# Chunks of four rows, two issuing queues and extra products in the selection of a DLRM tower

### What does this kernel compute?

```python
e = jnp.stack([tbl_f[ids[:, f]] for f in range(32)], axis=1)   # 1024 x 32 x 64; tables of 1000 to 125000 rows
idx_i, idx_j = np.triu_indices(32, k=1)                        # 496 pairs of fields
left = jnp.einsum('bpd,pde->bpe', e[:, idx_i], W)              # W: 496 x 64 x 64
z = jnp.sum(left * e[:, idx_j], axis=-1)
h = jnp.concatenate([z, dense_ctx], axis=1)                    # 1024 x 512
h = jnp.maximum(h @ W_top1 + b_top1, 0.0)                      # 512 x 512
h = jnp.maximum(h @ W_top2 + b_top2, 0.0)                      # 512 x 256
y = h @ W_top3                                                 # 256 x 1
```

### What does the change do?

A chunk is now 4 rows. Each of 125 partitions still holds 8 rows of a table, as two groups of 4; the one-hot matrix is made for both groups, in three operations of two fields instead of one of four and one of two, and TensorE adds two products of 256 columns in PSUM where it made one of 512. VectorE multiplies 4 rows by the mask, then adds the upper two to the lower two and those two to each other, where a reduce summed 8. The 112-partition part of each table is issued by SyncE and the 13-partition part by ScalarE ahead of its other loads; before, SyncE issued both. TensorE gets a product of 512 columns whose result nobody reads (`fill`) right after the identity is made, and one ahead of the first step of blocks 13, 12, 11, 10 and 9.

```diff
@@ -25,10 +25,11 @@
 assert ROWS == PART and FEATURES == KT * PART
 
 PICKED = 6
-CHUNK, CHUNKS = 8, 125
-SHIFT = 3
+CHUNK, CHUNKS, SHIFT = 4, 250, 2
+GROUPS = 2
+HOLDERS = CHUNKS // GROUPS
 SPLIT = 112
-SPREAD_FIRST = 4
+FILL_BLOCKS = (13, 12, 11, 10, 9)
 PAUSED, PAUSE = 23, 470
 RING = 3
 PROD_RING = 8
@@ -121,6 +122,9 @@
     return next(s for s, step in enumerate(STEPS) if step.block == m)
 
 
+FILL_STEPS = [first_step(m) for m in FILL_BLOCKS]
+
+
 def last_step_of_tile(k):
 
     return max(s for s, step in enumerate(STEPS) if any(PART * k <= c < PART * (k + 1) for c in step.columns()))
@@ -172,15 +176,15 @@
         def sem(name):
             return ctx.enter_context(nc.semaphore(name))
 
-        assert all(tables[f].shape[0] == CHUNK * CHUNKS for f in range(FIRST_PICKED, FIELDS)) and CHUNK == 1 << SHIFT
+        assert all(tables[f].shape[0] == CHUNK * CHUNKS for f in range(FIRST_PICKED, FIELDS)) and CHUNK == 4 == 1 << SHIFT
         ids_sb = sb("ids_sb", [PART, FIELDS], INT32)
         parts = sb("parts", [PART, 2, PICKED], INT32)
         parts_f = sb("parts_f", [PART, 2, PICKED])
-        chunk_of = sb("chunk_of", [PART, 1])
+        chunk_of = sb("chunk_of", [PART, GROUPS])
         place_of = sb("place_of", [PART, CHUNK])
         mask = sb("mask", [PART, PICKED, CHUNK])
-        whole = sb("whole", [PART, PICKED, CHUNK * DIM])
-        hot = sb("hot", [PART, PICKED, ROWS])
+        whole = sb("whole", [PART, PICKED, GROUPS, CHUNK * DIM])
+        hot = sb("hot", [PART, PICKED, GROUPS, ROWS])
         rows = sb("rows", [PART, FIELDS, DIM])
 
         x_stat = sb("x_stat", [PART, BLOCKS, ROWS])
@@ -209,13 +213,14 @@
         y_bank = TILE_USE[0] % TURN_BANKS
         y_acc = turned[0:1, 1 - y_bank, 0, :]
 
-        spread = [turned[0:CHUNKS, 0, :, :], turned[0:CHUNKS, 1, 0:PICKED - SPREAD_FIRST, :]]
+        last_bank = left[:, 2, 1, :, :].rearrange("p n e -> p (n e)").rearrange("p (n b) -> p n b", b=ROWS)
+        spread = [bank[0:HOLDERS, 0:2, :] for bank in (turned[:, 0, :, :], turned[:, 1, :, :], last_bank)]
 
         ids_in, ids_split, ids_cast = sem("ids_in"), sem("ids_split"), sem("ids_cast")
         chunk_numbers, place_numbers = sem("chunk_numbers"), sem("place_numbers")
         whole_in = [sem(f"whole_in{n}") for n in range(PICKED)]
         spread_ready, hot_made, mask_made = sem("spread_ready"), sem("hot_made"), sem("mask_made")
-        found_ready, masked, picked = sem("found_ready"), sem("masked"), sem("picked")
+        found_ready, masked, halved_pick, picked = sem("found_ready"), sem("masked"), sem("halved_pick"), sem("picked")
         fields_in = [sem(f"fields_in{m}") for m in range(FIRST_PICKED // 2)]
         w_in = [sem(f"w_in{n}") for n in range(len(W_LOADS))]
         w1_in, w2_in, w3_in = sem("w1_in"), sem("w2_in"), sem("w3_in")
@@ -229,6 +234,10 @@
         h2_relu = [sem(f"h2_relu{t}") for t in range(O2)]
         y_added, y_ready, y_out = sem("y_added"), sem("y_ready"), sem("y_out")
 
+        def table(n):
+
+            return tables[FIRST_PICKED + n].rearrange("(r g q) d -> r g (q d)", g=GROUPS, q=CHUNK)
+
         def dve_sums(s):
 
             return sum(t <= s for t in DVE_SUMS)
@@ -239,9 +248,7 @@
         def _(sp):
             sp.dma_start(ids_sb[:, :], ids).then_inc(ids_in, 16)
             for n in PICK_ORDER:
-                table = tables[FIRST_PICKED + n].rearrange("(r q) d -> r (q d)", q=CHUNK)
-                sp.dma_start(whole[0:SPLIT, n, :], table[0:SPLIT, :]).then_inc(whole_in[n], 16)
-                sp.dma_start(whole[SPLIT:CHUNKS, n, :], table[SPLIT:CHUNKS, :]).then_inc(whole_in[n], 16)
+                sp.dma_start(whole[0:SPLIT, n, :, :], table(n)[0:SPLIT, :, :]).then_inc(whole_in[n], 16)
             for n, (first, end) in enumerate(W_LOADS):
                 cols = slice(DIM * first, DIM * end)
                 sp.dma_start(w[:, cols], W[:, cols]).then_inc(w_in[n], 16)
@@ -257,7 +264,7 @@
             pool.wait_ge(ident_zeroed, 1)
             nc.gpsimd.affine_select(out=ident[:, :], in_=ident[:, :], compare_op=ALU.not_equal, fill=1.0,
                                     base=0, pattern=[[-1, PART]], channel_multiplier=1).then_inc(ident_made, 1)
-            nc.gpsimd.iota(chunk_of[:, :], pattern=[[0, 1]], base=0, channel_multiplier=1,
+            nc.gpsimd.iota(chunk_of[:, :], pattern=[[1, GROUPS]], base=0, channel_multiplier=GROUPS,
                            allow_small_or_imprecise_dtypes=True).then_inc(chunk_numbers, 1)
             nc.gpsimd.iota(place_of[:, :], pattern=[[1, CHUNK]], base=0, channel_multiplier=0,
                            allow_small_or_imprecise_dtypes=True).then_inc(place_numbers, 1)
@@ -318,22 +325,33 @@
                     if k == 0 and o % 2:
                         last.then_inc(h1_ready, 1)
 
+            def fill(bank):
+
+                nc.tensor.matmul(bank.rearrange("p n e -> p (n e)"), ident[:, :],
+                                 ident[:, :].unsqueeze(1).broadcast_to([PART, BANK // PART, PART]), start=True, stop=True)
+
             pe.wait_ge(ident_made, 1)
+            fill(left[:, 0, 0, :, :])
             pe.wait_ge(ids_cast, 1)
             for k, n in enumerate(PICK_ORDER):
-                nc.tensor.transpose(spread[k // SPREAD_FIRST][:, k % SPREAD_FIRST, :],
-                                    parts_f[:, 0, n:n + 1].broadcast_to([PART, CHUNKS]), ident[:, :]).then_inc(spread_ready, 1)
+                nc.tensor.transpose(spread[k // 2][:, k % 2, :], parts_f[:, 0, n:n + 1].broadcast_to([PART, HOLDERS]),
+                                    ident[:, :]).then_inc(spread_ready, 1)
             for k, n in enumerate(PICK_ORDER):
-                pe.wait_ge(hot_made, k // SPREAD_FIRST + 1)
+                pe.wait_ge(hot_made, k // 2 + 1)
                 pe.wait_ge(whole_in[n], 32)
-                nc.tensor.matmul(left[:, k // 2, k % 2, :, :].rearrange("p n e -> p (n e)"), hot[0:CHUNKS, k, :],
-                                 whole[0:CHUNKS, n, :], start=True, stop=True).then_inc(found_ready, 1)
+                for g in range(GROUPS):
+                    last = nc.tensor.matmul(left[:, k // 2, k % 2, 0:CHUNK, :].rearrange("p n e -> p (n e)"),
+                                            hot[0:HOLDERS, k, g, :], whole[0:HOLDERS, n, g, :],
+                                            start=(g == 0), stop=(g == GROUPS - 1))
+                last.then_inc(found_ready, 1)
             loads_seen = set()
             for s, step in enumerate(STEPS):
                 if s >= RING:
                     pe.wait_ge(prod_ready, s - RING + 1)
                 else:
                     pe.wait_ge(masked, s + 1)
+                if s in FILL_STEPS:
+                    fill(left[:, s % RING, 0, :, :])
                 for u, (at, what, which) in enumerate(TRANSPOSES):
                     if at == s:
                         (turn_fields if what == "x" else turn_tile)(which, u)
@@ -423,21 +441,25 @@
                                     place_of[:, :].unsqueeze(1).broadcast_to([PART, PICKED, CHUNK]),
                                     ALU.is_equal).then_inc(mask_made, 1)
             dve.wait_ge(chunk_numbers, 1)
-            for b, (first, end) in enumerate(((0, SPREAD_FIRST), (SPREAD_FIRST, PICKED))):
-                dve.wait_ge(spread_ready, end)
-                nc.vector.tensor_tensor(hot[0:CHUNKS, first:end, :], spread[b],
-                                        chunk_of[0:CHUNKS, :].unsqueeze(2).broadcast_to([CHUNKS, end - first, ROWS]),
+            for p in range(PICKED // 2):
+                dve.wait_ge(spread_ready, 2 * p + 2)
+                nc.vector.tensor_tensor(hot[0:HOLDERS, 2 * p:2 * p + 2, :, :],
+                                        spread[p].unsqueeze(2).broadcast_to([HOLDERS, 2, GROUPS, ROWS]),
+                                        chunk_of[0:HOLDERS, :].unsqueeze(1).unsqueeze(3).broadcast_to([HOLDERS, 2, GROUPS, ROWS]),
                                         ALU.is_equal).then_inc(hot_made, 1)
             dve.wait_ge(mask_made, 1)
             for p, n in enumerate(PICK_ORDER[::2]):
                 dve.wait_ge(found_ready, 2 * p + 2)
-                terms = prod[:, PROD_RING - 1 - p, :, :, :]
-                nc.vector.tensor_tensor(terms, left[:, p, :, :, :],
+                terms = prod[:, PROD_RING - 1 - p, :, 0:CHUNK, :]
+                nc.vector.tensor_tensor(terms, left[:, p, :, 0:CHUNK, :],
                                         mask[:, n:n + 2, :].unsqueeze(3).broadcast_to([PART, 2, CHUNK, DIM]),
                                         ALU.mult).then_inc(masked, 1)
                 dve.wait_ge(masked, p + 1)
-                nc.vector.tensor_reduce(rows[:, FIRST_PICKED + n:FIRST_PICKED + n + 2, :],
-                                        terms.rearrange("p f q d -> p f d q"), AXIS.X, ALU.add).then_inc(picked, 1)
+                nc.vector.tensor_tensor(terms[:, :, 0:2, :], terms[:, :, 0:2, :], terms[:, :, 2:4, :],
```

(6 more changed lines are left out.)

### What did one profiled run look like?

The page is one execution under the profiler, slowest core; times in us unless marked ns, Lnnn a source line. Parts: engine busy times, 40 slices in busy tenths (PEclk is TensorE's granted clock), DMA queues, the critical chain, the costliest instruction groups (busy, mean ns, idle before and its releaser), DMA issues.

```text
span 87.7 us, 1229 instructions; the slowest of 8 cores (85.8 to 87.7 us)
## 1 busy us (share of the span) xinstructions
PE 65.9 (75%) x270; PEld 32.0 (36%) x270; DVE 62.5 (71%) x89; ACT 47.1 (54%) x347; POOL 63.7 (73%) x95
## 2 busy tenths in 40 slices
PE   0276599631889997999737499987799279898981
PEld 0250334120322443383222133222643243882870
DVE  0240059997433879999999999999979969955011
ACT  0500000111222633599999999987989598771510
POOL 3379899899899899899820099999999999960000
PEclk9999999998555579999999999999999999888888
DMA  0629999999999999999710000000000000000000
GB/s 8 118 43 292 256 286 364 331 345 312 309 347 338 312 288 346 326 298 353 229 38 0 4 0 4 0 0 0 0 0 0 0 11 0 0 0 0 0 0 0
DMA packets 5525, 12.19 MB, mean 139 GB/s; under 512 B 1791, under 2 KB 2432, under 8 KB 5518
## 3 DMA queue, kind: packets, MB, share of 16 engines
q1 hardware_dynamic: 3854, 11.25, 40.6%
q0 software_dynamic: 832, 0.85, 4.3%
q10 hardware_dynamic: 832, 0.01, 0.5%
HBM read 12.12 MB, written 0.00 MB: 138 GB/s over the span
## 4 chain that ended last, share of the span: by engine, by line
DVE 27%; PE 25%; POOL 20%; issue 10%; DMA 8%; ACT 5%; SPq 2%; DVEq 0%; ACTq 0%
POOL prod L278 20%; DVE prod L399 15%; PE left L349 9%; DMA whole<-in_tbl 8%; PE left L316 5%; DVE rows L439 4%; DVE z L412 4%; DVE prod L435 3%; PE left L372 2%; PE turned L363 2%; PE left L329 2%; ACT prod L483 2%; PE turned L296 2%; ACT x_stat L474 2%; SPq L243 1%
## 5 line engine op out<-in xcount | busy, mean ns | idle before, releaser
L349 PE MATMUL left<-w,x_stat 64*128 64x512 f32 (+4 forms) x174 | 39.3, 542 | 4.8 <-DVE prod L399 3.1
L483 ACT ACTIVATE prod<-prod 128x64 f32<-128x64 f32 x160 | 38.7, 244 | 6.0 <-DVE prod L399 5.9
L399 DVE TENSOR_TENSOR prod<-left,rows 128x1024 f32<-128x1024 f32 (+3 forms) x36 | 37.0, 1037 | 6.3 <-PE left L349 6.3
L278 POOL TENSOR_TENSOR prod<-prod 128x384 f32<-128x384 f32 (+5 forms) x38 | 26.4, 716 | 7.6 <-DVE prod L399 6.1
L483 ACT ACTIVATION_READ_ACCUMULATOR prod<-prod 128x1 f32 x160 | 30.1, 188 | 0.0
L268 POOL DMA_INDIRECT rows<-in_tbl,ids_sb x26 | 24.9, 956 | 6.2 <-issue 4.4
L349 PEld LDWEIGHTS left<-w,x_stat 64*128 64x128 f32 x174 | 16.6, 200 | 19.7 <-DVE prod L399 11.9
L412 DVE TENSOR_REDUCE z<-prod 128x12 f32<-128x192 f32 (+9 forms) x36 | 17.5, 491 | 1.7 <-POOL prod L278 1.4
L474 ACT COPY x_stat<-turned 128x128 f32<-128x128 f32 x16 | 4.0, 254 | 22.7 <-PE turned L296 22.6
L267 POOL MEMSET pause<- 128x470 f32 x23 | 11.7, 507 | 0.0
L329 PE MATMUL left<-whole,hot 125*128 125x512 f32 x12 | 9.0, 904 | 2.2 <-DMA whole<-in_tbl 2.2
(11 more groups left out here) (29 smaller groups left out, 19.3 us busy)
## 6 DMA issues: line engine op xcount, KB each, us to landing
w<-in_W SPq DMA_DIRECT2D x8, 736.0 KB, 20.6
w<-in_W SPq DMA_DIRECT2D x2, 704.0 KB, 10.5
whole<-in_tbl SPq DMA_DIRECT2D x6, 224.0 KB
w<-in_W_top SPq DMA_DIRECT2D x1, 1024.0 KB, 31.4
w<-in_W_top SPq DMA_DIRECT2D x1, 512.0 KB, 28.3
w<-in_W SPq DMA_DIRECT2D x1, 448.0 KB, 7.7
rows<-in_tbl,ids_sb POOLq DMA_INDIRECT x26, 6.7
w<-in_W SPq DMA_DIRECT2D x1, 192.0 KB, 6.8
```

The source lines that it names most:

```text
L278: fold = nc.gpsimd.tensor_tensor(terms[:, :, :, 0:width], terms[:, :, :, 0:width], terms[:, :, :, width:2 * width], ALU.add)
L349: last = nc.tensor.matmul(left[:, s % RING, bank, k:k + count, :].rearrange("p n e -> p (n e)"), x, w[at, DIM * place:DIM * (place + count ...
L399: nc.vector.tensor_tensor(out.rearrange("p h n e -> p h (n e)"), factor.rearrange("p h n e -> p h (n e)"), fields.unsqueeze(1).broadcast_t ...
L483: last = nc.scalar.activation(terms, terms, ACT.Copy, accum_out=z[:, col:col + 1])
```

### What were the times without the change?

| | before |
|---|---|
| median of 3 runs | 89.14 us (88.31 to 90.26) |
| profiled execution, its own time | 89.55 us |
| its span, slowest core | 87.7 us |
| spans of the 8 cores | 85.8 to 87.7 us |
| busy: TensorE, VectorE, ScalarE, GpSimd | 65.9, 62.5, 47.1, 63.7 us |

### What did the forecast say?

VectorE, then TensorE, was taken to bound the early stages and GpSimd's folds the end; 4.5 us for selection plus 1 us behind it, at most about 5.5 us carried, 4.6 us taken, gave 84.5 us, between 82.5 and 87.5 us.

### Did it help?

New time over old: 0.945, so faster.

The changed kernel took 84.15 us (median of 4 runs, 83.23 to 84.39) against 88.97 us before (4 runs, 88.31 to 90.26): a ratio of 0.945, 95% interval 0.938 to 0.952. The profiled execution took 84.18 us; its spans were 80.6 to 82.4 us on the eight cores, 85.8 to 87.7 us before.

The account below looks back on a forecast made before the run.

Parts of the forecast that it names:

- VectorE loses 5 us, and the last pair comes 3 us earlier because TensorE then limits: Selection of the six fields: VectorE's 3.1 us a pair becomes 1.4 us; last pair picked near 18.1 us instead of 21.15.
- an estimate of 0.28 us: Selection on VectorE: the second, smaller addition per pair, estimated from the step between 512 and 256 elements.
- Earlier tables and a quicker clock may add 2 us to the selection; 4.5 us in all are counted: Selection: SyncE issuing half as many table loads and a quicker TensorE clock may bring another 2 us; 4.5 us counted.
- If the unread products hold the upper clock, the early blocks gain 4 us, and the products give back all but 1 us: TensorE's stage from selection to 31 us: about 4 us gained at the upper clock, less fills ahead of ready work; net 1 us.
- the 0.9 us of the prediction: TensorE's stage after the selection: cost of each of three or four fills standing ahead of ready work.
- GpSimd caps what can be carried, at about 5.5 us: Downstream, GpSimd's folds bind from 50.46 us and it idles from 45 to 50 us; at most about 5.5 us carries.
- 4.6 us reach the end: End of the kernel: 4.6 us taken of the at most about 5.5 us that can be carried there.
- The other side: a low clock and unread products eat the gain, 89.5 us: Stage after selection: clock stays low, four fills of 1.4 us and more eat selection's gain; 89.5 us; slower given 0.07.
- a selection term: Selection of the six fields: 4.5 us counted, from VectorE's shorter work, earlier tables and a quicker clock.
- a term for the stage behind it: TensorE's stage from the selection to 31 us: net gain of 1 us counted if fills hold the upper clock.

### Why the prediction came out right, and where its sum did not

The main cause of the measured outcome is the selection's arithmetic on VectorE. A pair of fields costs it 1.40 us instead of 3.1 us, and with that change alone, all tables on one queue and no unread products, the kernel took 83.96 us (ratio 0.945 to the kernel before), the same as the whole change with 84.15 us (0.945). Conversely, the two queues and the unread products on top of the old selection gave nothing: 89.86 us, ratio 1.014 with an interval that holds 1. How the saving divides between half the rows and additions in place of a reduce was not tried.

The prediction's steps, one by one:

- *VectorE loses 5 us, and the last pair comes 3 us earlier because TensorE then limits.* Right, to the size. Each operation cost what the nearest operation of its size had cost (0.69, 0.42, 0.29 us against 0.69, 0.41 and an estimate of 0.28 us). With the selection alone the last pair came at 17.0 us on the mean of the cores, 3.2 us before the 20.2 us of the kernel before.
- *Earlier tables and a quicker clock may add 2 us to the selection; 4.5 us in all are counted.* The selection gained more: all parts together put the last pair at 14.2 us on the mean, 6.1 us earlier than before. With the two queues and no unread products it came at 14.6 us, so most of the further 2.8 us are the second queue's. But they are not in the time, since the kernel without either part is as fast.
- *If the unread products hold the upper clock, the early blocks gain 4 us, and the products give back all but 1 us.* The products did hold the clock, at 1.00 through the early blocks on every core, but the 1 us did not come out. From the last pair to VectorE's start on block 10 the kernel before needed 10.1 us on the mean, the changed kernel 9.6 us: 0.5 us. Of these, nothing can be credited to the products. With the two queues kept and only the products left out, the clock fell to 0.50 on all eight cores, and the stage still took 9.3 us on the mean (8.2 to 10.5 us), though on three cores part of that was a wait of 1.8 to 3.0 us for gathered rows. What the sum left out is that the shorter sums alone can keep the clock up. In the kernel before, TensorE had waited for VectorE's sums, was busy 0.48 and 0.34 us in the two stretches of 2 us before 21 us, and then stood at 0.50. With the shorter sums and nothing else the clock stayed at 1.00 through that stage on five of eight cores, which needed 6.65 us; the other three, whose clock fell, needed 9.0 us. The products added to that kernel make it 9.6 us on every core. So they cost 3.0 us where the clock had stayed up, and a fall of the clock cost 2.4 us. In the changed kernel each product held TensorE up for about 0.96 us, from its start to that of the next work, close to the 0.9 us of the prediction.
- *GpSimd caps what can be carried, at about 5.5 us.* Right, and this is why the time does not tell the variants apart. GpSimd issues its last gather until 44 us whatever the selection does, and the folds behind it (its adding of halves and quarters) take 18.3 us in either kernel. VectorE's first input of the folds follows the start of block 10 by 19.1 us, so any start of block 10 before about 24.9 us is swallowed. The whole change has it at 23.0 to 24.8 us, the selection alone at 23.0 to 25.8 us, the kernel before at 29.8 to 31.3 us. The folds moved by 5.4 us on the mean of the cores, from 49.5 to 44.1 us. With the gathers' pauses halved the folds waited for VectorE again, at 42.1 to 43.2 us on the four cores of the die that ran undisturbed.
- *4.6 us reach the end.* The medians moved by 4.82 us. Comparing the slowest cores, the folds ended 6.5 us earlier and the span fell by 5.3 us; the changed kernel's slowest core spent 65 to 70 us at a clock of 0.50, which most of its cores did not.
- *The other side: a low clock and unread products eat the gain, 89.5 us.* It is what the two together do when the old selection stays, 89.86 us. With the new selection and the unread products the clock did not fall in that stage.

So the mechanism of the forecast was right where it mattered: VectorE's sums in front, GpSimd's gathers as the cap. In between, a selection term that was too small (4.5 us, measured 6.1) and a term for the stage behind it that was too large (1 us, measured 0.5 and not the unread products' doing) came to 6.5 us together where 5.5 us were counted, and the cap cut off what was left over. That part is luck: two of the three things changed earned no time, though the sum counted 2.5 us for them.

The Trainium skill (VectorE: DVE Perf Modes, section "Rules for kernel authors") calls `tensor_reduce` "the slowest DVE op" and advises restructuring. The traces agree as far as they go: summing 8 rows of two fields took 1.88 us as a reduce, and summing the 4 rows that were left took 0.71 us as two additions, so half the rows and the other operation are in that difference together.

### What carries over to other kernels?

When a slow consumer leaves TensorE waiting and its clock is low afterwards, shorten the consumer first: the clock may come back by itself, as it did here on five of eight cores. Products that nobody reads stand in TensorE's order ahead of ready work and must be priced as such (here 3.0 us against a clock that cost 2.4 us). Price them in the kernel that they are meant for, too: with the tables on two queues the stage took 9.3 us on the mean without them and 9.6 us with them. Before adding a second and third remedy to one stage, find the engine that will bind next and the latest start that it still honours; here every start of block 10 before about 24.9 us bought nothing. Try each part alone: three parts together and one of them alone gave the same time.

### What did the runs show of the hardware?

TensorE's clock before the fall, as the windows of the kernel before show it on its slowest core (PE busy is the first number after the length, the granted clock the one before the last two):

```profile
17.00:19.00 2.00, 0.48 (x3) 0.30 (x5) 2.00 (x2) 0.31 (x2) 1.79 (x3) 1.00 0.99 339
19.00:21.00 2.00, 0.34 (x4) 0.14 (x4) 1.97 (x2) 0.00 (x0) 1.72 (x3) 1.00 1.02 318
21.00:23.00 2.00, 1.40 (x5) 0.65 (x5) 0.48 (x2) 0.27 (x1) 1.83 (x3) 0.59 0.99 310
```

With the new selection alone core 7's clock fell too, though TensorE had not been that idle:

```profile
17.00:19.00 2.00, 1.29 (x8) 0.58 (x10) 0.83 (x3) 0.72 (x5) 1.67 (x4) 1.00 1.00 338
19.00:21.00 2.00, 1.65 (x7) 0.58 (x9) 1.13 (x3) 0.84 (x7) 1.84 (x3) 0.61 1.01 321
```

Cores 0, 1, 2, 4 and 6 kept theirs in the same stage, and the runs don't show what set them apart. How busy TensorE was just before does not tell the cases apart: the first two lines are core 0 of the kernel with two queues and no unread products, whose clock fell near 16.8 us; the last two are core 1 with the new selection alone, whose clock stayed at 1.00, though its 4 us look the same.

```profile
13.00:15.00 2.00, 1.10 (x9) 0.59 (x7) 1.69 (x5) 0.43 (x2) 1.83 (x4) 1.00 0.94 296
15.00:17.00 2.00, 1.29 (x8) 0.60 (x7) 0.83 (x3) 0.74 (x5) 1.80 (x3) 0.95 1.00 341
...
15.00:17.00 2.00, 1.10 (x9) 0.59 (x7) 1.65 (x4) 0.43 (x2) 1.67 (x4) 1.00 1.01 351
17.00:19.00 2.00, 1.29 (x8) 0.61 (x9) 0.83 (x3) 0.75 (x5) 1.83 (x3) 1.00 1.03 324
```

The four products of 512 columns took 1.13 us at the upper level and 2.08 us at the lower.

Second, the reduce's price depends on more than its elements. In the kernel before, a sum over 64 adjacent elements took 1.08 us for 896 elements, while 128 sums of 8 elements that lie 256 bytes apart took 1.88 us for 1024. Which of the two differences, the distance or the number of sums, costs the time was not tried.

Third, with the pauses of about 0.5 us between GpSimd's gathers halved, the cores of one die took 89 to 100 us in the profiled execution, the other die's 78.8 to 80.3 us, and it was the same die in all six executions. That the shorter pauses brought this on is not shown.
